# Norm of the rows in two parts and late weights taken up earlier, at the joint of the second step and the graph layer

## The diff under test

The loads of the late weights are issued when the last adjacency product is done, ahead of the loads of the last three input rows. VectorE makes the weight products and the first norm (row tiles 0 to 23) in the turn that finishes the last sum; ScalarE takes its roots and norms row tile 0 ahead of the last `y_norm`. The norm of row tiles 24 and 25 follows after four row tiles (`EARLY` pairs) of `h_product`, for which the loop over pairs is split in two on ScalarE and VectorE.

```diff
@@ -40,6 +40,7 @@
 FILL = ((1, 3, 4, 4, 4, 4, 2), (3, 3, 3, 3, 3, 3, 3, 2))
 SLACK = 4e-6
 WARM = 28
+EARLY = 2
 
 
 FIRST = ((0.264, 2.558, -2.683), (0.143, 2.265, -2.499))
@@ -296,6 +297,18 @@
             iteration(NT - 1, 1, True, True, False)
             iteration(NT, 0, False, True, False)
 
+        def late_steps(eng, iteration, last_norm):
+
+            iteration(0, 0, True, False, True)
+            for first, end in ((0, EARLY), (EARLY, PAIRS - 1)):
+                with eng.Fori(first, end) as pr:
+                    iteration(2 * pr + 1, 1, True, True, True)
+                    iteration(2 * pr + 2, 0, True, True, True)
+                if first == 0:
+                    last_norm()
+            iteration(NT - 1, 1, True, True, False)
+            iteration(NT, 0, False, True, False)
+
 
         @block.sync
         def _(sp):
@@ -359,13 +372,15 @@
                 with sp.Fori(2, PAIRS - 1) as pr:
                     for u in range(2):
                         loads(2 * pr + u, u)
-                for k in range(NT - 2, NT if step == 0 else NT + 3):
+                for k in range(NT - 2, NT):
                     loads(k, k % 2)
             sp.wait_ge(adj_used, 4 * NT + 2)
             sp.dma_start(wh_sb, wh).then_inc(late_in, 16)
             sp.dma_start(wg_sb, wg).then_inc(late_in, 16)
             sp.dma_start(rows_sb, rows[:, 2 * D:5 * D]).then_inc(late_in, 16)
             sp.dma_start(gb_sb[:, :], gate_bias).then_inc(late_in, 16)
+            for k in range(NT, NT + 3):
+                load_x_row(k - 3)
 
             def load_full(k, par):
                 for half in range(2):
@@ -843,6 +858,14 @@
                 act.drain()
                 nc.scalar.activation(row, row, ACT.Identity, scale=root, bias=offset).then_inc(y_normed, 1)
 
+            def roots(count, rows):
+
+                act.wait_ge(stats_ready, count)
+                nc.scalar.activation(std[:, rows], std[:, rows], ACT.Ln)
+                act.drain()
+                nc.scalar.activation(rstd[:, rows], std[:, rows], ACT.Exp, scale=-0.5).then_inc(std_ready, 1)
+                act.wait_ge(rstd_ready, count)
+
             nc.scalar.preload_act_table_set("natural_log_exp_and_others")
             for step in range(2):
                 def iteration(k, par):
@@ -869,6 +892,9 @@
                             one()
                         if two:
                             two()
+                    if step == 1 and k is NT + 1:
+                        roots(2, slice(0, NT - 2))
+                        norm_relu(stage[:, 4 * D:5 * D], 0, x1_row(0)).then_inc(h_ready, 1)
                     if step == 1 and real(k - 2):
                         y_norm(k - 2)
 
@@ -880,12 +906,6 @@
                     act.wait_ge(xb_ready, 1)
                 tiles(act, iteration)
 
-
-            act.wait_ge(stats_ready, 2)
-            nc.scalar.activation(std[:, :], std[:, :], ACT.Ln)
-            act.drain()
-            nc.scalar.activation(rstd[:, :], std[:, :], ACT.Exp, scale=-0.5).then_inc(std_ready, 1)
-            act.wait_ge(rstd_ready, 2)
 
             def h_product(k, par, begins, ends, ahead):
                 if ahead:
@@ -899,8 +919,7 @@
                     copy(hb[:, bass.ds(3 * (k - 1), 3)], of_hh[:, D:D + 3])
                     copy(slb[:, bass.ds((k - 1) * P, P)], of_sl[:, 0:P]).then_inc(hh_ready, 1)
 
-            norm_relu(stage[:, 4 * D:5 * D], 0, x1_row(0)).then_inc(h_ready, 1)
-            steps(act, h_product)
+            late_steps(act, h_product, lambda: roots(3, slice(NT - 2, NT)))
             act.drain().then_inc(sl_ready, 1)
 
 
@@ -932,9 +951,9 @@
             V.memset(signs[:, 1:2], 1.0)
             V.tensor_scalar(real_row[:, :], ident[:, P - 1:P], -1.0, 1.0, ALU.mult, ALU.add)
 
-            def copy_rows(first, h_first, keep_rows):
-
-                with dve.Fori(0, PAIRS) as pr:
+            def copy_rows(first, h_first, keep_rows, pairs=(0, PAIRS)):
+
+                with dve.Fori(*pairs) as pr:
                     for u in range(2):
                         k = 2 * pr + u
                         dve.wait_ge(h_ready, h_first + k + 1)
@@ -945,16 +964,16 @@
                         V.tensor_copy(tr[u][:, 0:2 * P], bank_t[u][:, 0:2 * P])
                         dve.drain().then_inc(tr_ready, 1)
 
-            def norms(count):
-
-                both = mvs[:, :].rearrange("p (k t) -> p k t", t=2)
-                dve.drain()
-                V.tensor_scalar(std[:, :], both[:, :, 1], LN_EPS, None, ALU.add).then_inc(stats_ready, 1)
+            def norms(count, rows):
+
+                both = mvs[:, :].rearrange("p (k t) -> p k t", t=2)[:, rows, :]
+                dve.drain()
+                V.tensor_scalar(std[:, rows], both[:, :, 1], LN_EPS, None, ALU.add).then_inc(stats_ready, 1)
                 dve.wait_ge(std_ready, count)
                 if count == 1:
-                    V.reciprocal(rstd[:, :], std[:, :])
-                dve.drain()
-                V.scalar_tensor_tensor(out=shift[:, :], in0=both[:, :, 0], scalar=-1.0, in1=rstd[:, :],
+                    V.reciprocal(rstd[:, rows], std[:, rows])
+                dve.drain()
+                V.scalar_tensor_tensor(out=shift[:, rows], in0=both[:, :, 0], scalar=-1.0, in1=rstd[:, rows],
                                        op0=ALU.mult, op1=ALU.mult).then_inc(rstd_ready, 1)
 
             for k in range(NT):
@@ -964,7 +983,7 @@
             dve.drain()
             for k in range(NT):
                 V.bn_aggr(mvs[:, 2 * k:2 * k + 2], x_stats[:, 6 * k:6 * k + 6])
-            norms(1)
+            norms(1, slice(0, NT))
             copy_rows(0, 0, True)
 
             def mass_above(e, bound):
@@ -1299,6 +1318,23 @@
                 dve.drain()
                 V.tensor_copy(mvs[:, bass.ds(2 * k, 2)], mv[:, 2:4])
 
+            def late_weights():
+
+                dve.wait_ge(late_in, 64)
+                dve.wait_ge(tr_done, chunk_of(1, NT - 1) + 9)
+
+                for c in range(2):
+                    w_sa = wh_sb[:, c * WH:c * WH + D]
+                    for i, (a, w) in enumerate(((a_left, work), (a_right, work2))):
+                        dve.drain()
+                        V.scalar_tensor_tensor(out=w, in0=w_sa, scalar=-1.0, in1=a, op0=ALU.mult, op1=ALU.mult,
+                                               accum_out=n_w[:, 2 * c + i:2 * c + i + 1])
+                dve.drain()
+                for c in range(2):
+                    V.tensor_scalar(w_left[c][:, :], ones[:, :].to_broadcast([P, P]), n_w[:, 2 * c:2 * c + 1], None, ALU.mult)
+                    V.tensor_copy(wh_sb[:, c * WH + D + 2:c * WH + D + 3], n_w[:, 2 * c + 1:2 * c + 2])
+                dve.drain().then_inc(w_left_ready, 1)
+
             for step in range(2):
                 def iteration(k, par):
                     if real(k):
@@ -1310,6 +1346,9 @@
                         row_max(step, k + 1, 1 - par)
                     if real(k - 1):
                         add_self(step, k - 1)
+                    if step == 1 and k is NT + 1:
+                        late_weights()
+                        norms(2, slice(0, NT - 2))
                     if step == 1 and real(k - 2):
                         add_y(k - 2)
                     if step == 1 and real(k - 3):
@@ -1330,22 +1369,10 @@
                 tiles(dve, iteration)
 
 
-            dve.wait_ge(late_in, 64)
-
-            for c in range(2):
-                w_sa = wh_sb[:, c * WH:c * WH + D]
-                for i, (a, w) in enumerate(((a_left, work), (a_right, work2))):
-                    dve.drain()
-                    V.scalar_tensor_tensor(out=w, in0=w_sa, scalar=-1.0, in1=a, op0=ALU.mult, op1=ALU.mult,
-                                           accum_out=n_w[:, 2 * c + i:2 * c + i + 1])
-            dve.drain()
-            for c in range(2):
-                V.tensor_scalar(w_left[c][:, :], ones[:, :].to_broadcast([P, P]), n_w[:, 2 * c:2 * c + 1], None, ALU.mult)
-                V.tensor_copy(wh_sb[:, c * WH + D + 2:c * WH + D + 3], n_w[:, 2 * c + 1:2 * c + 2])
-            dve.drain().then_inc(w_left_ready, 1)
+            copy_rows(chunk_base(2), NT, False, (0, EARLY))
             x1_stats(NT - 1)
-            norms(2)
-            copy_rows(chunk_base(2), NT, False)
+            norms(3, slice(NT - 2, NT))
+            copy_rows(chunk_base(2), NT, False, (EARLY, PAIRS))
 
 
             n_sr = hb.rearrange("p (k t) -> p k t", t=3)[:, :, 2]
```

## What the kernel has to compute

```python
def layernorm(x): ...          # mean and variance over the 256 features, eps 1e-5
def reference(x, adj, ...):                         # x 3327 x 256, adj 3327 x 3327, about 1% filled
    h = maximum(layernorm(x), 0)
    Xf = Xb = Xa = h                                # L0: two steps
    for s in range(2):
        A = top_p_softmax((Xa @ W1) @ W2 @ (Xa @ W3).T, 0.9)
        Xf, Xb, Xa = Rf @ Xf, Rb @ Xb, A @ Xa       # Rf, Rb: adj + I over its row and column sums
        Z = Z + Xf @ U1[s] + Xb @ U2[s] + Xa @ U3[s]
    x = x + layernorm(h + Z) * gamma + beta
    h = maximum(layernorm(x), 0)                    # L1: the graph layer
    attn_a = sigmoid(concat([adj @ h, h]) @ Wa.T + ba)
    attn_b = sigmoid(concat([adj @ h, h]) @ Wb.T + bb)
    hh = h @ W_sa
    e = where(adj != 0, exp(-leaky_relu((hh @ a_left)[:, None] + (hh @ a_right)[None, :], 0.01)), 0)
    x_a = (e / (e.sum(1) + 1e-5)) @ hh
    x_b = adj @ (h @ W_gcnb) + b_gcnb
    return x + sigmoid(attn_a * x_a + attn_b * x_b)
```

## The kernel as it stood

| | |
|---|---|
| median of 3 runs (lowest, highest) | 2871.22 us (2870.72, 2871.36) |
| profiled execution: time, span | 2872.1 us, 2870.2 us |
| busy share of the span: PE, DVE, ACT, POOL | 94%, 76%, 60%, 4% |
| mean granted TensorE clock | 0.979 |
| last matmul of the second step begins / first product of the graph layer's rows begins | 2182.68 us (16 matmuls, 3.62 us) / 2198.84 us |
| TensorE idle before the first transposes of the rows | 11.25 us |
| first score of the graph layer begins | 2264.57 us |

### One profiled run, no edit

The page is one execution under the profiler, slowest core; times in us unless marked ns, Lnnn a source line. Parts: engine busy times, 40 slices in busy tenths (PEclk is TensorE's granted clock), DMA queues, the critical chain, the costliest instruction groups (busy, mean ns, idle before and its releaser), DMA issues.

```text
span 2870.2 us, 41212 instructions
## 1 busy us (share of the span) xinstructions
PE 2702.0 (94%) x11968; PEld 1999.1 (70%) x11968; DVE 2186.2 (76%) x5101; ACT 1731.7 (60%) x3180; POOL 122.2 (4%) x170
## 2 busy tenths in 40 slices
PE   6699999999998499999999999999998999999997
PEld 4577777777776266666666666656666888888886
DVE  4677777777776688889888888889883477766773
ACT  4878877877883777777777777777753311111110
POOL 0000000000000001010101000100111000000000
PEclk9899999999999699999999999999999999999999
DMA  1121121111112011111111111111101022222220
GB/s 71 41 68 50 50 75 50 50 62 63 50 51 74 25 37 42 39 42 39 42 39 42 39 42 39 42 41 40 52 29 64 24 77 83 96 77 77 77 79 29
DMA packets 40599, 151.10 MB, mean 53 GB/s; under 512 B 5937, under 2 KB 19696, under 8 KB 40048
## 3 DMA queue, kind: packets, MB, share of 16 engines
q1 hardware_dynamic: 40432, 149.53, 15.1%
HBM read 142.70 MB, written 3.41 MB: 51 GB/s over the span
## 4 chain that ended last, share of the span: by engine, by line
PE 35%; DVE 34%; DVEq 15%; issue 10%; ACT 3%; ACTq 1%; DMA 1%; POOL 0%; SPq 0%; POOLq 0%
PE bank_l L657 10%; PE bank_t L652 10%; DVE cand L1027 6%; DVE a_buf L1018 6%; DVE tops L1262 5%; DVEq L974 5%; PE bank_s L524 5%; DVE a_buf L1094 4%; PE bank_xa L478 4%; DVEq L1229 2%; DVEq L1216 2%; DVE ranked L1034 1%; DVE col_part L1237 1%; DVEq L1239 1%; PE bank_l L512 1%
## 5 line engine op out<-in xcount | busy, mean ns | idle before, releaser
L524 PE MATMUL bank_s<-fb,ring 128*128 128x512 f32 x1352 | 619.2, 594 | 0.0
L524 PEld LDWEIGHTS bank_s<-fb,ring 128*128 128x128 f32 x1352 | 252.2, 189 | 243.8 <-issue 234.3
L478 PE MATMUL bank_xa<-xs,tr 128*128 128x256 f32 x1352 | 325.5, 382 | 10.3 <-ACT tr L670 10.3
L524 PE MATMUL bank_s<-xs,ring 128*128 128x257 f32 x1352 | 326.1, 379 | 0.0
L478 PE MATMUL bank_xa<-xa,tr 128*128 128x256 f32 x1352 | 321.0, 379 | 0.0
L478 PEld LDWEIGHTS bank_xa<-xa,tr 128*128 128x128 f32 x1352 | 251.9, 189 | 86.3 <-issue 59.8
L652 PE MATMUL bank_t<-fb,e 128*128 128x258 f32 x1352 | 299.0, 380 | 1.3 <-ACT fb L670 1.3
L657 PE MATMUL bank_l<-xa,kq 128*128 128x257 f32 x1352 | 297.9, 379 | 2.1 <-DVE kq L1366 2.1
L909 ACT ACTIVATE a_buf<-a_buf 128x3328 f32<-128x3328 f32 x26 | 77.4, 2977 | 356.0 <-DVE a_buf L1359 356.0
L478 PEld LDWEIGHTS bank_xa<-xs,tr 128*128 128x128 f32 x1352 | 247.8, 189 | 59.9 <-ACT tr L670 28.7
L652 PEld LDWEIGHTS bank_t<-fb,e 128*128 128x128 f32 x1352 | 255.8, 189 | 40.2 <-issue 1.5
(11 more groups left out here) (217 smaller groups left out, 3973.3 us busy)
## 6 DMA issues: line engine op xcount, KB each, us to landing
ring<-in_adj_t SPq DMA_DIRECT2D x104, 832.0 KB, 4.5
e<-in_adj_t SPq DMA_DIRECT2D x52, 832.0 KB, 5.8
fb<-in_x SPq DMA_DIRECT2D x2, 1664.0 KB, 8.4
q_st<-kq SPq DMA_DIRECT2D x104, 32.0 KB, 3.1
kq<-in_x SPq DMA_DIRECT2D x26, 128.0 KB, 4.3
out<-stage SPq DMA_DIRECT2D x25, 128.0 KB, 1.7
kq<-in_u_all SPq DMA_DIRECT2D x1, 1536.0 KB, 6.7
ring<-in_rows SPq DMA_DIRECT2D x1, 384.0 KB, 3.6
```

The source lines that it names most:

```text
L478: last = mm(o, tr[par][:, b * P:(b + 1) * P], other, start=start, stop=stop)
L524: last = mm(bank_s[:, 0:width], ring[:, half, b * P:(b + 1) * P], src[:, j * row:j * row + width], start=(j == 0), stop=(j == NT - 1))
```

## Measured

The edit hardly moved the run time (-0.16%).

The changed kernel takes 2866.38 us (median of 12 runs, 2865.05 to 2868.71) against 2870.84 us for the kernel before in 12 runs beside it: 4.46 us or 0.16% less, ratio 0.9984 with a 95% interval of 0.9976 to 0.9992 (2.3 to 6.9 us less). The profiled execution took 2866.41 us, its span is 2864.5 us.

What follows compares the result with a forecast made beforehand. TensorE was taken to idle 11.25 us behind a serial chain before the graph layer; 8.2 (earlier start) + 2.2 (clock) - 2.4 (stall) = 8.0 us gave 2863.2 us; predicted 2863.6 us, range 2861.8 to 2866.3 us.

Steps and rivals of the forecast that it cites:

- both waits: TensorE's wait ahead of the graph layer's first product, shortened by 8.2 us, and a new stall of about 2.4 us.
- The first product 8.2 us earlier: Graph layer's start: only row tile 1's ReLU and transposes remain ahead, so the first product begins about 2190.6, not 2198.84.
- A stall of 2.4 us at the fifth row tile: After four row tiles VectorE's copy of the fifth waits for ScalarE's copies and last two roots, about 2.4 us.
- The clock kept, worth 2.2 us: TensorE keeps its clock through the remaining gap near 3.9 us, saving about 2.2 us over the first product; 6 in 10.
- the likeliest sum: Whole kernel with the clock kept: 8.0 us gained, 2863.2 us.
- the forecast's lower branch: Clock falls all the same at the gap ahead of the first product: gain 5.8 us, 2865.4 us.
- The forecast's way to no change: Clock falls as before; new loops and second norm stall over 2.4 us: near 2866.5 us; within 0.2% given 0.27.

## Afterwards

### Why the forecast was right on the direction and on both waits, and wrong on the clock

**Main cause of the measured time.** A row tile is 128 rows; the graph layer's first products go through 26 of them, 2.41 us each. The change brings the first of these products forward from 12.54 to 4.00 us after the last sum of the second step, 8.54 us, and hands 4.15 us of that back at the fifth row tile: 2.37 us of waiting, because ScalarE takes the roots of the last two row tiles only behind its copies of the fourth, and 1.78 us because TensorE's granted clock then fell to half (0.50). With the first row tile 0.52 us quicker than before (4.15 against 4.67 us), that is 8.54 + 0.52 - 4.15 = 4.91 us off this stretch in the traces, and 4.46 us off the median. With the roots moved ahead of those copies, the 4.15 us became 0.45 and the kernel took 2862.67 us, against 2871.39 for the kernel before beside it.

**The first product 8.2 us earlier: right.** The forecast placed it behind the last norm of the second step (`y_norm`), one ReLU and the transposes of row tile 1; it came there, 8.54 us earlier.

**A stall of 2.4 us at the fifth row tile: right.** It measured 2.37 us, by the chain the forecast gave: copies, roots, shift, copy.

**The clock kept, worth 2.2 us: wrong, and the step that failed.** The forecast held it likelier than not (6 in 10) that a gap of some 3.9 us ahead of the first product, broken by two transposes, would leave TensorE its full clock. TensorE idled 3.51 us behind those transposes, and the granted clock was 0.50 from 2190 to 2192 us; the first row tile took 4.15 us, which gave 0.52 us in place of 2.2. All four profiles that leave this gap open show it (3.55 to 4.15 us for that row tile); with the gap filled by 14 products of the identity, used by nothing, it took 2.45 us at a clock of 1.00.

**What the forecast left out: the clock at the new stall.** It priced the stall by its wait alone. The profile shows the clock falling there too, after only 2.20 us of idling, and the fifth row tile taking 4.19 us in place of 2.41. With 8 products of no use in the stall the product waited as long, the clock stayed at 1.00 and the row tile took 2.52 us. So the likeliest sum, 8.2 + 2.2 - 2.4 = 8.0 us, became 8.54 + 0.52 - 2.37 - 1.78 = 4.91 us; the forecast's lower branch, in which the clock falls at the first gap, had 5.8 us and missed the second fall as well.

**The forecast's way to no change: near in number, by another cause.** It had the clock fall at the first gap and the new loops and the second norm stall for more than 2.4 us, near 2866.5 us; 2866.38 was measured. The clock did fall, but the wait kept to 2.37 us and the rest was the clock's second fall: with the roots moved, the second norm and the second loop left 0.45 us.

**Loads on the way: not a cause.** The adjacency loads that the change moved onto the first products ran at 426 GB/s beside a first row tile of 2.45 us, when the gap ahead of it was filled.

**Which part of the change pays.** The stretch from the end of the last sum's matmuls to the first score of the graph layer took 78.27 us before and 73.36 us with the whole change. With the early weight loads and products alone, and one norm of all rows as before, it took 74.29 us: 3.98 of the 4.91 us. The split of the norm starts the products 5.75 us sooner still, but nets 0.93 us, since it brings the stall; with the roots moved ahead of the copies the stretch took 69.62 us, and the split is worth 4.67 us. Of the 3.98 us, 1.19 come from the clock, which was back sooner in the first row tile of that profile (3.48 us) than in the one of before (4.67 us); one profile of each cannot tell how far that is chance.

The Trainium skill (TensorE: Matmul & The Clock Gate, section "Why this matters for your kernels") advises against long idle gaps of TensorE between bursts of matmuls, lest its clock fall back. The traces agree for the gap of 3.51 us, and show the fall, in two profiles of three, after 2.2 us as well.

What stays open: how often the clock falls at the stall in executions that were not profiled. The whole times scatter too much (2865.05 to 2868.71 us for the changed kernel) to say.

### What to carry to other kernels

When a late item is taken out of a chain and put into the pipeline behind it, look at what each engine does in that turn, and put the item where its engine idles: here the same two activations cost 4.15 us behind ScalarE's copies and 0.45 us ahead of them. Price a new wait of TensorE with the slower clock that may follow it, not by the wait alone. And take apart a change of two parts before crediting both: the early weights alone brought 3.98 of the 4.91 us in the traces, and the other part came to its 4.67 us only when the roots stood in the right place.

### What the runs showed of the hardware that was not expected

- The granted clock fell to 0.50 after a stall in which TensorE idled 2.2 us: in two profiles out of three with such a stall left open behind a run of busy row tiles (the changed kernel; the one with 28 products of the identity in the gap ahead of the first row tile), and not in the third (14 products there). The same code at the stall can so have a row tile of 4.19 or of 2.51 us.
- When the clock falls varies too. The four profiles with the same code ahead of the first product gave the first row tile 4.15, 4.13, 4.12 and 3.55 us. In windows of 0.2 us, the clock fell 0.1 to 0.4 us after that product had begun in the first three; in the fourth it fell about 1.0 us ahead of it and was back 2.3 us into the row tile, where the changed kernel had it back after 3.5 us.
- A product of the 128 x 128 fp32 identity by itself shows as two matmuls: 18 products as 36 in 4.18 us, or 0.23 us for one.
